# A recommendation tower: a sixth pair of tables by one-hot product, two samples in each gram product, and every gram over DRAM

### What is the reference?

```python
# 512 samples, 26 tables; a table has 1000, 1250, 12500 or 125000 rows of 128 floats
e = jnp.stack([tbl_0[ids[:, 0]], ..., tbl_25[ids[:, 25]]], axis=1)
all_vecs = jnp.concatenate([dense[:, None, :], e], axis=1)              # 512 x 27 x 128
inter = jnp.einsum('bnd,bmd->bnm', all_vecs, all_vecs)                  # a 27 x 27 gram per sample
rows, cols = np.triu_indices(27, k=1)
z = jnp.concatenate([dense, inter[:, rows, cols]], axis=1)              # 128 + 351
h = jnp.concatenate([z, dense], axis=1)                                 # 607
h = jnp.maximum(h @ W_top1 + b_top1, 0.0)                               # 607 x 512
h = jnp.maximum(h @ W_top2 + b_top2, 0.0)                               # 512 x 256
y = h @ W_top3                                                          # 256 x 1
```

### What does the change do?

- Tables 24 and 25 join the one-hot product as a sixth pair; GpSimd gathers 14 tables a tile in place of 16. The sixth pair is done in two halves of the batch (`last`), and the grams of tiles 0 and 1 stand between parts of the second half.
- A gram matmul takes the 54 vectors of two samples against themselves: 64 matmuls of 54 columns a tile in place of 128 of 26. It is evacuated whole in four parts a tile, through three PSUM banks.
- All four tiles go over DRAM. Each tile is stored by four transfers and read back by diagonals of the gram, in six. `ZL`, `w1_last` and `late` are gone; layer 1 has three pair blocks for every tile.
- The begin: the first pair's ids come as 4 KB and are spread over the partitions by a matmul with ones, in place of a 512 KB broadcast transfer; the first two tables come in halves and are split in halves.
- Layer 1 uses two PSUM banks in turn; layer 2 of late tiles writes its two halves to two banks.

```diff
-PAIRS = [((0, 1), 0), ((7, 10), 0), ((18, 19), 0), ((20, 21), 0), ((22, 23), 0)]
+PAIRS = [((0, 1), 0), ((7, 10), 0), ((18, 19), 0), ((20, 21), 0), ((22, 23), 0), ((24, 25), 0)]
...
 def program():
...
-    steps += grams[0] + rows[2][:1] + grams[1] + rows[2][1:] + grams[2]
-    steps += one[0] + early[:1] + two[0] + one[1] + three[0] + early[1:2] + two[1]
-    steps += early[2:] + three[1] + grams[LAST] + one[2] + two[2] + [("one", LAST, "dense")] + three[2]
-    steps += late + [("one", LAST, "pairs")]
-    steps += [("late", h) for h in range(NH)] + [("one", LAST, "late")] + two[LAST] + three[LAST]
+    steps += [("last", 0, range(CH))] + rows[2][:1] + [("lastout", 0)] + rows[2][1:2] + [("last", 1, range(HALF))]
+    steps += gram[0] + gram[1] + [("last", 1, range(HALF, CH))] + rows[2][2:] + [("lastout", 1), ("add",)] + rows[3][:1]
+    steps += gram[2] + one[0] + rows[3][1:2] + two[0] + one[1] + rows[3][2:] + three[0]
+    steps += gram[3] + two[1] + one[2] + three[1] + two[2] + three[2] + one[3] + two[3] + three[3]
...
 # SyncE
+            def save(t):
+                for q in (NK * t + NK - 2, NK * t + NK - 1):
+                    name, count = evacuated(q)
+                    sp.wait_ge(pulled[name], count)
+                for j in range(QUAD):
+                    at = 64 * (j // TWO) + NVEC * (j % TWO)
+                    sp.dma_start(scratch[t, j], GT[at:at + SAVED, t % 2, NVEC * (j % TWO):NVEC * (j % TWO + 1), :]
+                                  .rearrange("p c g -> p (c g)")).then_inc(saved[t], 16)
+            def fetch(t):
+                sp.wait_ge(saved[t], 16 * QUAD)
+                grams_of = scratch[t].rearrange("j n c -> j (n c)")
+                for block_of in BLOCKS:
+                    begin = (block_of.row * STEP + block_of.s) * GROUPS
+                    steps = grams_of[:, begin:begin + block_of.rows * STEP * GROUPS]
                     sp.dma_start(
-                        Z[at:at + height, t, :, 0:cols, :].rearrange("p j k g -> p j (k g)"),
-                        scratch[t].rearrange("(j n) c -> n j c", j=QUAD)[0:height, :, col * GROUPS:(col + cols) * GROUPS],
+                        Z[block_of.at:block_of.at + block_of.rows, t, :, block_of.kt:block_of.kt + block_of.cols, :]
+                        .rearrange("p j k g -> p j (k g)"),
+                        steps.rearrange("j (n c) -> n j c", c=STEP * GROUPS)[:, :, 0:block_of.cols * GROUPS],
                     ).then_inc(z_in[t], 16)
+            save(0)
+            save(1)
+            fetch(0)
+            fetch(1)
+            save(2)
+            fetch(2)
+            save(3)
+            fetch(3)
...
 # TensorE
+            def last(h, chunks):
+                i = NP - 1
+                tiles = slice(2 * h, 2 * (h + 1))
+                if chunks[0] == 0:
+                    pe.wait_ge(pair_out, 2 * (i - 1 + h))
+                for c in chunks:
...
+                    for part in (high, low):
+                        for s in range(2):
...
+                            mm = nc.tensor.matmul(
+                                bank[LAST_BANKS[h][s]][:, tiles, :].rearrange("p t b -> p (t b)"),
+                                part[:, i % 2, s, c, :], hot[:, c, s, 2 * h * P:2 * (h + 1) * P],
+                                start=c == 0 and part is high, stop=c == CH - 1 and part is low)
...
-                for g in range(GH):
-                    for j in range(QUAD):
-                        b = QUAD * (GH * h + g) + j
-                        mm = nc.tensor.matmul(gram_bank(h)[SLOTS * j:SLOTS * j + (n if t < LAST else EARLY), 0:n - 1, g],
-                                              XT[:, t, b, 0:n if t < LAST else EARLY], XT[:, t, b, 1:n],
-                                              start=True, stop=True)
+                for g in range(GK):
+                    for i in range(TWO):
+                        b = QUAD * (GK * k + g) + TWO * i
+                        mm = nc.tensor.matmul(gram_bank(q)[64 * i:64 * i + TWO * NVEC, :, g],
+                                              XT[:, t, b:b + TWO, :].rearrange("p b s -> p (b s)"),
+                                              XT[:, t, b:b + TWO, :], start=True, stop=True)
...
+            pe.wait_ge(ones_set, 1)
+            for _ in range(WARM[0]):
+                nc.tensor.matmul(bank[PAIR_BANKS[0][0]][:, 0, :], ones[:], ones[:], start=True, stop=True)
+            for s in range(2):
+                pe.wait_ge(ids_round[s], 1)
+                nc.tensor.matmul(bank[SPREAD_BANKS[s]][:].rearrange("p t b -> p (t b)"), ones[:], ids_r[:, s, :],
+                                 start=True, stop=True).then_inc(ids_spread, 1)
```

More of the change, by code:

```diff
@@ L2 @@
 from concourse import mybir
+from collections import namedtuple
 from contextlib import ExitStack
@@ L12 @@
 TILES = BATCH // P
-LAST = TILES - 1
 QUAD = 4
-SLOTS = 32
+TWO = 2
 NCOL = NVEC - 1
 GROUPS = P // QUAD
-NH = 2
-GH = GROUPS // NH
+NK = 4
+GK = GROUPS // NK
+SAVED = NVEC + 1
 CH = 8
@@ L22 @@
 KT = 3
-KL = (NCOL + 3) // 4
-KE = 5
 RAWS = 5
-WARM = 24
+WARM = (8, 8)
 F32 = mybir.dt.float32
@@ L42 @@
 BASE = 2 * sum(first == 0 for _, first in PAIRS)
-EARLY = 4 * KE
-LATE = NCOL - EARLY
+EARLY = 2
+SPREAD_BANKS = [5, 4]
 PAIR_BANKS = [(0, 1), (2, 3)]
+LAST_BANKS = [PAIR_BANKS[(NP - 1) % 2], PAIR_BANKS[NP % 2]]
 ROW_BANKS = [4, 5]
-GRAM_BANKS = [6, 7]
-H1_BANKS = [0, 1, 2, 3]
-H2_BANK = 5
+GRAM_BANKS = [3, 6, 7]
+H1_BANKS = [0, 1]
+H2_BANK = 2
 def turns(t):
     start = 2 * sum(t >= first for _, first in PAIRS)
[L59 to L63, removed]
@@ L68 @@
[L68 to L73, removed]
+    return [range(b, min(b + 4, NVEC)) for b in range(start, NVEC, 4)]
+STEP = NVEC + 1
+Block = namedtuple("Block", "row rows s cols at kt")
+BLOCKS = [Block(0, NCOL, 1 + KT * b, KT, NCOL * b, 0) for b in range(4)]
+BLOCKS += [Block(0, P - 4 * NCOL, 13, 2, 4 * NCOL, 0), Block(P - 4 * NCOL, 5 * NCOL - P, 13, 1, 4 * NCOL, 2)]
@@ L76, in program @@
 def program():
     rows = {t: [("rows", t, b) for b in range(len(turns(t)))] for t in range(TILES)}
[L78 to L88, removed]
+    after_pair = {0: rows[0][:1], 1: rows[0][1:3], 2: rows[0][3:] + rows[1][:1], 3: rows[1][1:2], 4: rows[1][2:]}
@@ L89, in program @@
+    steps = [("start",)]
+    for i in range(NP - 1):
+        steps += [("pair", i, 0), ("high", i + 1), ("low", i + 1), ("hot", i + 1, 0), ("pair", i, 1), ("hot", i + 1, 1)]
         steps += after_pair[i][:1] + [("pairout", i)] + after_pair[i][1:]
-    steps += [("add",)]
-    grams = {t: [("gram", t, h) for h in range(NH)] for t in range(TILES)}
-    one = {t: [("one", t, "dense"), ("one", t, "pairs")] for t in range(TILES)}
+    gram = {t: [("gram", t, k) for k in range(NK)] for t in range(TILES)}
@@ L104, with part_done, late, h2_place @@
 ROWS = [s for s in PROGRAM if s[0] == "rows"]
-OH_END = PROGRAM.index(("pair", NP - 1, 1))
+OH_END = PROGRAM.index(("last", 1, range(HALF, CH)))
 TILE_ORDER = [s[1] for s in PROGRAM if s[0] == "two"]
 ROW_ENGINE = ["act" if PROGRAM.index(s) < OH_END or n % 2 else "dve" for n, s in enumerate(ROWS)]
-ROW_BANK = [ROW_BANKS[n % 2] if PROGRAM.index(s) < OH_END else ROW_BANKS[0] for n, s in enumerate(ROWS)]
+def part_done(n, half=1):
+    return 2 * half + n + 1 if n < 2 else n + 3
+def late(t):
+    return PROGRAM.index(("two", t)) > PROGRAM.index(ROWS[-1])
+def h2_place(t, c):
+    return (([H2_BANK] + ROW_BANKS)[c], 0) if late(t) else (H2_BANK, c)
 def rows_done(n):
     return ROW_ENGINE[n], ROW_ENGINE[:n + 1].count(ROW_ENGINE[n])
[L118 to L126, removed]
+def evacuated(q):
+    return ("dve", "act")[q % 2], q // 2 + 1
+def half_of(t):
+    return t * 2 // TILES
 def relu_done(t, u):
     return ("act", "dve")[u % 2], UC // 2 * TILE_ORDER.index(t) + u // 2 + 1
-def dlrm_tower(nc, dense, ids, hot_ids, hot_tables, tables, w1, w1_last, b1, w2, b2, w3, scratch, out):
+def dlrm_tower(nc, dense, ids, hot_ids, hot_tables, tables, w1, b1, w2, b2, w3, scratch, out):
     ctx = ExitStack()
@@ L173, in dlrm_tower @@
         dense_in = [sem(f"dense_in{t}") for t in range(TILES)]
+        first_ids_in = [sem(f"first_ids_in{s}") for s in range(2)]
+        ones_set = sem("ones_set")
+        ids_cleared = sem("ids_cleared")
+        ids_round = [sem(f"ids_round{s}") for s in range(2)]
+        ids_spread = sem("ids_spread")
+        hot_id_set = sem("hot_id_set")
+        first_half_in = [sem(f"first_half_in{s}") for s in range(2)]
         hot_id_in = [sem(f"hot_id_in{i}") for i in range(2)]
@@ L191, in dlrm_tower @@
         pair_out = sem("pair_out")
+        last_summed = sem("last_summed")
+        last_out = [sem(f"last_out{h}") for h in range(2)]
         turned = sem("turned")
@@ L203, in dlrm_tower @@
         h2_summed = sem("h2_summed")
-        h2_ready = [sem(f"h2_ready{c}") for c in range(VC)]
+        h2_ready = sem("h2_ready")
         y_summed = sem("y_summed")
@@ L207, in dlrm_tower, with gram_bank @@
         y_stored = sem("y_stored")
```

(164 more changed lines are left out.)

181 lines of the change are left out of this document (96 added, 85 removed).

### What did one profiled run look like?

The page is one execution under the profiler, slowest core; times in us unless marked ns, Lnnn a source line. Parts: engine busy times, 40 slices in busy tenths (PEclk is TensorE's granted clock), DMA queues, the critical chain, the costliest instruction groups (busy, mean ns, idle before and its releaser), DMA issues.

```text
span 177.8 us, 3993 instructions
## 1 busy us (share of the span) xinstructions
PE 113.5 (64%) x1772; PEld 95.9 (54%) x1772; DVE 61.2 (34%) x117; ACT 41.7 (23%) x82; POOL 68.0 (38%) x71
## 2 busy tenths in 40 slices
PE   6579992999949852000044635555999449889195
PEld 6468881888727621000033533345998449878194
DVE  5699959575185400000110210210124153212311
ACT  2151566500830070000130102101220153012310
POOL 1778777777777777776174000000000000000000
PEclk9969999699975996555555895555799966999858
DMA  5999867695149312121011033200300000000000
GB/s 141 364 394 294 318 159 292 152 385 174 52 95 362 112 44 59 44 59 50 9 48 44 7 116 123 44 7 24 108 12 0 4 6 4 0 4 4 0 4 0
DMA packets 8181, 18.31 MB, mean 103 GB/s; under 512 B 3680, under 2 KB 4324, under 8 KB 8036
## 3 DMA queue, kind: packets, MB, share of 16 engines
q1 hardware_dynamic: 5396, 11.53, 19.4%
q0 software_dynamic: 2048, 4.20, 8.3%
q10 hardware_dynamic: 720, 2.33, 3.6%
HBM read 16.76 MB, written 1.28 MB: 101 GB/s over the span
## 4 chain that ended last, share of the span: by engine, by line
PE 48%; issue 18%; another core or an unknown queue 15%; POOL 9%; DMA 5%; DVE 3%; ACT 1%
PE bank_ps L566 14%; PE bank_ps L478 13%; POOL vecs L290 9%; PE bank_ps L519 8%; PE bank_ps L495 5%; PE bank_ps L583 5%; DMA vecs<-tbl,idx 3%; DMA idx<-ids 2%; PE bank_ps L533 1%; PE bank_ps L610 1%; DVE XT L304 1%; ACT XT L413 1%; ACT ZL L413 1%; DVE hot L366 0%
## 5 line engine op out<-in xcount | busy, mean ns | idle before, releaser
L290 POOL DMA_INDIRECT vecs<-tbl,idx x64 | 67.3, 1051 | 26.8 <-issue 18.9
L413 ACT ACTIVATE XT<-bank_ps 128x512 f32<-128x512 f32 (+2 forms) x24 | 18.9, 888 | 62.4 <-remote 44.9
L495 PE MATMUL bank_ps<-ident,vecs 128*128 128x128 f32 x68 | 14.1, 324 | 30.1 <-DVE XT L304 20.4
L366 DVE TENSOR_SCALAR hot<-hot_id,row 128x1024 fp32r<-128x1024 int32 x40 | 28.3, 758 | 9.3 <-PE bank_ps L478 5.5
L478 PE MATMUL bank_ps<-hot,high 128*128 128x512 f32 x80 | 28.4, 452 | 3.7 <-ACT high L413 2.4
L495 PEld LDWEIGHTS bank_ps<-ident,vecs 128*128 128x128 f32 x68 | 9.3, 161 | 34.1 <-DVE XT L304 21.9
L478 PE MATMUL bank_ps<-hot,low 128*128 128x512 f32 x80 | 25.8, 416 | 1.9 <-issue 1.9
L519 PE MATMUL bank_ps<-XT 128*27 128x26 f32 (+1 forms) x1024 | 14.4, 207 | 19.5 <-issue 18.9
L519 PEld LDWEIGHTS bank_ps<-XT 128*27 128x27 f32 (+1 forms) x1024 | 12.4, 121 | 22.0 <-issue 21.8
L478 PEld LDWEIGHTS bank_ps<-hot,high 128*128 128x128 f32 x80 | 16.8, 218 | 9.5 <-issue 3.6
L478 PEld LDWEIGHTS bank_ps<-hot,low 128*128 128x128 f32 x80 | 16.5, 206 | 5.6 <-issue 2.0
(11 more groups left out here) (31 smaller groups left out, 55.4 us busy)
## 6 DMA issues: line engine op xcount, KB each, us to landing
raw<-hot_tables SPq DMA_DIRECT2D x9, 512.0 KB
hot_id<-hot_ids SPq DMA_DIRECT2D x4, 512.0 KB
raw<-w_last SPq DMA_DIRECT2D x1, 1792.0 KB
scratch<-GT ACTq DMA_DIRECT2D x3, 416.0 KB, 3.0
vecs<-tbl,idx POOLq DMA_INDIRECT x64
w_sb<-w SPq DMA_DIRECT2D x1, 768.0 KB
hot_id<-hot_ids ACTq DMA_DIRECT2D x1, 512.0 KB
raw<-hot_tables ACTq DMA_DIRECT2D x1, 512.0 KB
```

What stands on the lines that cost most here:

```text
L290: pool.indirect_dma_start(vecs[:, t % 2, slot - BASE, :], None, tables[f], bass.IndirectOffsetOnAxis(ap=idx[:, t, f:f + 1], axis=0),).then ...
L366: dve.tensor_scalar(hot[:, c, :, first * P:], hot_id[:, i % 2, :, first * P:], row[:, c:c + 1], None, ALU.is_equal).then_inc(hot_set, 1)
L413: return nc.scalar.activation(o, i, ACT.Copy)
L495: mm = nc.tensor.transpose(bank[ROW_BANK[n]][:, i, :], vecs[:, t % 2, slot - BASE, :], ident[:])
```

### What were the times without the change?

| what | value |
|---|---|
| measured time, median of 3 (lowest, highest) | 180.54 us (179.26, 180.97) |
| the profiled execution's own time | 179.62 us |
| its span | 177.8 us |
| TensorE: matmul busy / weight load busy | 113.5 us (64%) / 95.9 us (54%) |
| VectorE / ScalarE / GpSimd busy | 61.2 / 41.7 / 68.0 us |
| mean granted TensorE clock | 0.778 |
| DMA | 18.31 MB, mean 103 GB/s |

### Faster or slower?

Change in run time: -26.6%.

The kernel after takes 132.35 us (median of 10 runs, from 131.34 to 135.58) against 180.46 us (10 runs), a ratio of 0.734 with a 95% interval of 0.730 to 0.737: 48 us less. The prediction said 159 us, between 147 and 169. Some executions of any kernel come out a few per cent slower at a lower granted clock, and the ratios leave these out.

What follows compares the result with a forecast made beforehand. The prediction took TensorE's order to bound the kernel, pairs and transposes until 88 us, then grams and layers: 180.5 + 9 - 2 - 21 - 5 + 3 - 3 = 161.5, lowered to 159 us, 8 times in 10 between 147 and 169.

Steps and rivals of the forecast that it cites:

- the time rise by 7: Before about 88 us: plus 9 for the sixth pair, less about 2 for the quicker begin.
- the eight gathers that go were not the last wait: Before about 88 us: the eight gathers removed from GpSimd were given no gain.
- the 18 us open: Before the last pair's evacuations at 88 us: 18 us after TensorE's last record at 69.62, left unexplained.
- 2.5 off: Likeliest time lowered from 161.5 to 159 us, as the unexplained 18 us may partly go with w1_last and some gathers.
- The sixth pair: Before about 88 us: the added pair's product of 32 full-width matmuls' worth of columns on TensorE, taken as plus 9 us.
- the lower of my two figures: Sixth pair's product: 7.3 us at 0.23 us a matmul; the other figure was 14 at 0.45.
- The early begin: At the kernel's start: the quicker begin gives back about 2 us.
- The grams: Behind 88 us: cost follows instructions; two samples a matmul take four tiles from about 37 us to 16, minus 21.
- Layer 1: Late path behind 88 us: 56 layer-1 records and the pulls into ZL go in exchange for 24, minus 5 us.
- Transposes: On TensorE's chain behind 88 us: fewer transposes, minus 3 us.
- The bare round trip over DRAM: Last tile: stores, fetches and landings of some 13 us, about 10 covered by layers of earlier tiles, plus 3.

### Why was the prediction wrong: what held TensorE was GpSimd's stream of gathers?

**The main cause.** Of the 46.7 us by which the span fell, 33.6 lie behind the last gather: 16.6 in grams, since two samples share a matmul, 10.0 in layer 1 and 7.8 in transposes (the rest took 0.8 more). The other 13.1 lie before it, where the prediction had the time rise by 7. There the time is set by GpSimd. While it issues its indirect gathers one after another, TensorE's completion signals reach ScalarE, VectorE and GpSimd late, and TensorE's own issue is held as well. With the same 64 KB for each of the 64 gathers moved by plain transfers from the same queue, in the same number of packets (rows in order, so the lookup is left out), the kernel before took 140.1 us in place of 179.4. Not all of these 39 us are the hold: from 27.8 to 31.0 us TensorE stood in front of rows whose last gathers landed at 29.6 and 31.1 us, and with plain transfers the same rows were in by 19.0.

The work behind the first gram goes at its own pace only once the stream of gathers has ended. The change has it end at 82.5 us in place of 95.6. The first gather starts at 2.8 us in place of 4.7, the stop near the end lasts 1.6 us in place of 4.8, and 56 gathers keep GpSimd busy for 61.6 us in place of 67.3 for 64, with eight pauses of 0.3 us fewer: together 13.1. Eight gathers put back into the kernel after, into a buffer that nobody reads, cost 12.4 us; eight taken out of the kernel before gave 11.4. The end of the stream alone moved by less, 6.3 us later and 7.6 us earlier in the traces, so the price of a gather holds more than its own 1.3 us.

**The step that failed first: "the eight gathers that go were not the last wait".** The prediction put the eight gathers at nothing. The profile names no wait for a gather at the end of the pairs, and the rows used there had landed in time, so I took them as hidden. Yet ScalarE's and VectorE's first work after the pairs came 18 us after TensorE's records, with a releaser that the profile could not name ("remote"). I read that as the pairs really ending near 88 us, left the 18 us open and took 2.5 off for them. The times of the signals settle it: the last five came at 87.92, 87.98, 88.04, 88.10 and 88.16 us, although the four matmuls of a step take 0.91 us at the least. A product that was merely slow could not do that; and with one stop added to the gathers, from 69.8 us on, the same evacuations began at 73.5 us in place of 88.1.

**The sixth pair: plus 9 us, 2.0 paid.** It was worked out as if TensorE's own work set the time up to there. The stream set it, and the first half of the sixth pair (70.8 to 77.8 us) lies under it. Only 2.0 us of its second half stand behind the stream. The product itself costs the lower of my two figures, 7.3 us: with plain transfers in place of the gathers a pair advances by 0.91 us in each of its eight steps.

**The early begin: minus 2, right by another way.** By the sum for the stream it counts because the first gather starts 1.9 us earlier, and not because the first pair does, at 6.7 us in place of 9.4. No run tried the begin alone.

**The grams: minus 21, right in mechanism.** In this range of sizes their price is that of instructions. In the kernel after a tile's 64 matmuls of 54 columns take 3.41 us and 128 of 27 columns 6.59, 53 and 51 ns each; with the gram matmuls of all four tiles doubled in this way the kernel took 12.2 us more. Behind the stream the grams give 16.6 us; the rest of what I counted was in the crawl under the stream, which goes by the gathers. An fp32 matmul leaves two records, so a record takes 26 ns. The Trainium skill, in the page TensorE: Matmul & The Clock Gate, section "Wait — 56ns, not 53.3ns?", says that the start-to-start time of matmuls does not drop below about 25 ns however few columns they have. As a mean over a gram the traces agree; for single starts the records do not: in the bursts of the kernel before 128 records take 1.72 us, 13 ns each, and only with the stops between bursts is it 27 to 30 ns.

**Layer 1: minus 5, measured minus 10.0.** The number of records fell by 32 of 160, 3.6 us at the 0.112 us that a record takes in the kernel after. Half a microsecond was a wait for VectorE. The other 5.9 are the clock: at the lower level the blocks of 32 records took up to 5.9 us in place of 3.6, and a record 0.22. The granted clock of the kernel before was at its lower level from 105.8 to 126.3, 143.4 to 150.2 and 167.3 to 174.1 us, each time beginning in or behind a gram; in the profiled execution of the kernel after it is at the full level from 87.4 us to the end (its other executions had a mean of 0.87 to 0.92 against 0.935 in this one, so not all of them kept that level). Before each fall stood the narrow gram matmuls, with bursts of about 1.5 us and stops of about 2. The same page of the Trainium skill (Part 1) says that activity lifts the clock gate and idling lets it fall; the falls behind grams with stops fit that. With each gram matmul split in two of 54 by 27 columns the clock was full from 76.3 us on as well, so the number of matmuls alone does not do it; whether the stops or the narrower operands do, no run told apart.

**Transposes: minus 3, measured minus 7.8.** Before, the last 13 transposes of tile 2 took turns on one PSUM bank and needed 6.7 us between two grams; after, two banks serve them, and two of the four groups are done before the stream ends.

**The bare round trip over DRAM: plus 3, not paid.** The fourth tile's fetches were all issued by 119.8 us, and layer 1 of that tile started at 122.7 with no wait before it. The 9.4 us of layers of earlier tiles behind the last gram covered it.

So the forecast of 159 us was 27 us too high. Some 18 of them are the first part, where I had plus 7 and the stream made it minus 13.1, with 2.0 of the sixth pair behind it; layer 1, the transposes and the round trip are 13 more, and the grams, counted 4 too high, and the 2.5 us I took off go against them. The last 2.6 us are layers 2 and 3 and waits, which took 1.2 less, and the difference between the time, which fell by 48.1, and the span, which fell by 46.7.

### What carries over to other kernels?

A stream of indirect gathers from GpSimd can cost far more than its waits show. Where engines wait on "remote", or TensorE's signals come out in a bunch, look for the moment at which GpSimd stops: if all goes on within a few microseconds of it, count the kernel's first part by the gathers, 1.25 to 1.55 us each here, and try first to make them fewer, earlier or plain. A stop put between them let the held signals out but gained nothing, as the gathers behind it held the next work. Matmuls as small as these (54 columns and fewer) are counted by instruction, not by column; pack two samples in one where the output allows.

### What did the runs show of the hardware?

- Plain and indirect transfers from GpSimd, with the same 2048 packets and 4.20 MB, act differently on TensorE: 39 us between them in the kernel before, 28 in the kernel after. The Trainium skill, in DMA: Bandwidth & Descriptors, section "SWDGE vs HWDGE vs iDMA", says that software on GpSimd builds the descriptors of direct and indirect transfers alike. The plain transfers from GpSimd did not hold TensorE, so that alone is not the cause. In which part of the chip an indirect gather holds it stays open.
- The hold isn't there from the start. In the kernel before the signals of the first two pairs come in time, to 27 us, with 16 gathers issued; those of the next three pairs end 5, 12 and 22 us behind TensorE's records. Once it had set in, it came back fast: with gathers taken up again at 73.7 us after the added stop, and at 88.4 in the kernel before, TensorE's issue was held again some 3 us later. In the kernel before with eight gathers fewer, which stop for 5.0 us up to 65.6 and for 4.8 us up to 74.2, the fourth and the fifth pair passed behind these stops with their signals in time, beside gathers. What begins the hold was not tried.
- Held signals come out 0.06 us apart: 4.4 us after the stream stops in the kernel before, 1.3 in the kernel after, 3.6 with one stop added. With eight gathers more the signal comes 5.6 us after the end.
- Under the stream TensorE's issue advances in steps of about 0.7 us or twice that, also in grams, which raise few signals.
